# Four stages in flight and a new order of every engine in a six-layer attention and feed-forward kernel

**Trace summary.** The page is one execution under the profiler, slowest core; times in us unless marked ns, Lnnn a source line. Parts: engine busy times, 40 slices in busy tenths (PEclk is TensorE's granted clock), DMA queues, the critical chain, the costliest instruction groups (busy, mean ns, idle before and its releaser), DMA issues.

```text
span 2209.6 us, 97293 instructions
## 1 busy us (share of the span) xinstructions
PE 2097.1 (95%) x43488; PEld 1360.0 (62%) x43621; DVE 1617.6 (73%) x2715; ACT 957.1 (43%) x1608; POOL 1206.5 (55%) x1337
## 2 busy tenths in 40 slices
PE   4899999999999999999999999999999899999997
PEld 2566666666666666666666666666666654545553
DVE  4888888888888888888888888888888422424333
ACT  1455555555455554545555554545455211111100
POOL 3776676767766676767767677666777200000000
PEclk9999999999999999999999999999999759999868
DMA  3001011010110001110111100110100000000000
GB/s 103 32 23 41 32 61 51 32 41 23 69 51 32 32 32 61 47 46 23 41 56 45 42 32 37 55 51 32 41 32 32 31 1 1 5 1 5 0 5 5
DMA packets 22504, 76.39 MB, mean 35 GB/s; under 512 B 3537, under 2 KB 5074, under 8 KB 21842
## 3 DMA queue, kind: packets, MB, share of 16 engines
q1 hardware_dynamic: 22098, 70.30, 8.4%
HBM read 18.91 MB, written 1.05 MB: 9 GB/s over the span
## 4 chain that ended last, share of the span: by engine, by line
PE 89%; DVE 5%; issue 3%; ACT 2%; POOL 1%; SPq 0%; DMA 0%; DVEq 0%; POOLq 0%
PE big L435 25%; PE big L487 14%; PE big L444 8%; PE low L501 8%; PE low L541 7%; PE big L688 7%; PE big L463 7%; PE big L693 4%; PE low L551 3%; PE big L457 2%; ACT gates L859 2%; DVE hist L1115 1%; PE low L516 1%; PE low L510 1%; DVE new_part L1113 1%
## 5 line engine op out<-in xcount | busy, mean ns | idle before, releaser
L435 PE MATMUL big<-wqkv_s,x 128*128 128x512 f32 x1152 | 567.7, 623 | 13.9 <-issue 7.6
L328 POOL TENSOR_TENSOR rot<-rot 128x1024 f32<-128x1024 f32 x192 | 453.2, 2360 | 197.2 <-DVE rot L962 197.2
L347 POOL TENSOR_TENSOR rot<-rot,rn 128x1024 f32<-128x1024 f32 x192 | 365.2, 1902 | 11.3
L487 PEld LDWEIGHTS big<-v,probT 32*32 32x32 f32 x24576 | 269.8, 104 | 144.1 <-issue 140.1
L487 PE MATMUL big<-v,probT 32*32 32x64 f32 x24576 | 337.5, 223 | 16.5 <-issue 11.9
L435 PEld LDWEIGHTS big<-wqkv_s,x 128*128 128x128 f32 x1152 | 202.9, 192 | 203.8 <-issue 176.2
L961 DVE TENSOR_TENSOR rot<-big,tab 128x1024 f32<-128x1024 f32 x192 | 231.9, 1208 | 89.9 <-ACT sq L756 83.3
L756 ACT ACTIVATE sq<-big 128x1024 f32<-128x1024 f32 x192 | 196.3, 1022 | 224.1 <-PE big L435 224.1
L1112 DVE SCALAR_TENSOR_TENSOR kept_part<-gates,hist 128x8 f32<-128x8 f32 x256 | 42.9, 168 | 276.7 <-ACT gates L859 270.2
L688 PEld LDWEIGHTS big<-hist,cellh 128*128 128x128 f32 x1024 | 159.1, 215 | 134.8 <-DVE hist L1115 127.5
L353 POOL TENSOR_TENSOR prob<-prob,rs 128x1024 f32<-128x1024 f32 x96 | 182.6, 1902 | 104.4 <-DVE rs L990 104.3
(11 more groups left out here) (121 smaller groups left out, 2726.7 us busy)
## 6 DMA issues: line engine op xcount, KB each, us to landing
kT<-kT SPq DMA_DIRECT2D x48, 512.0 KB, 3.0
v<-v SPq DMA_DIRECT2D x48, 512.0 KB, 2.9
wqkv_s<-wk SPq DMA_DIRECT2D x6, 512.0 KB, 4.5
wqkv_s<-wq SPq DMA_DIRECT2D x6, 512.0 KB, 3.5
wqkv_s<-wv SPq DMA_DIRECT2D x6, 512.0 KB, 3.5
wo_s<-wo SPq DMA_DIRECT2D x6, 512.0 KB, 3.5
w_s<-w SPq DMA_DIRECT2D x6, 341.0 KB, 3.4
w_s<-w SPq DMA_DIRECT2D x6, 192.0 KB, 2.6
```

The source lines that it names most:

```text
L328: pool.tensor_tensor(rot[:, buf, :], rot[:, buf, :], rot2[:, buf, :], ALU.add).then_inc(s["add_" + name], 1)
L347: pool.tensor_tensor(kv_order(rot[:, buf, :]), kv_order(rot[:, buf, :]), rn[:, t, :].unsqueeze(2).broadcast_to([P, HEADS, DH]), ALU.mult). ...
L435: mm = pe.matmul(big[:, slot, 512 * half:512 * half + 512], x[:, g, 2 * c + w].rearrange("p b i -> p (b i)"), wqkv_s[:, INNER * k + 512 * ...
L487: mm = pe.matmul(big[32 * row:32 * row + 32, slot, 256 * b + 64 * q:256 * b + 64 * q + 64], probT[32 * b:32 * b + 32, w, h % 2, h // 2, ha ...
```

**Old kernel.**

| | before |
|---|---|
| time, median of 3 runs | 2211.94 us (2211.8 to 2215.86) |
| time of the profiled execution | 2211.61 us |
| its span in the profile | 2209.6 us |
| TensorE busy (PE, matmul) | 2097.1 us, 95% |
| VectorE busy (DVE) | 1617.6 us, 73% |
| GpSimd busy (POOL) | 1206.5 us, 55% |
| ScalarE busy (ACT) | 957.1 us, 43% |
| chain that ended last | PE 89%, DVE 5%, issue 3%, ACT 2%, POOL 1% |

**Task.**

```python
def l2norm(t):
    return t / jnp.maximum(jnp.linalg.norm(t, axis=-1, keepdims=True), 1e-12)

def attn_layer(x, Wqkv, qs, ksc, Wo):
    q, k, v = jnp.split(x @ Wqkv, 3, -1)           # then split into 16 heads of 64
    q = l2norm(q) * qs
    k = l2norm(k) * ksc
    q = q * cos * scale + rotate_half(q) * sin * scale
    k = k * cos * inv + rotate_half(k) * sin * inv
    return local_attention(q, k, v) @ Wo           # softmax over 64 keys, masked

def ffn_layer(x, g, bln, W1, b1, W2, b2):
    xn = (x - mu) / jnp.sqrt(var + 1e-05) * g + bln
    a, gate = jnp.split(xn @ W1 + b1, 2, -1)
    return a * jax.nn.gelu(gate, approximate=False) @ W2 + b2

for i in range(6):
    x = attn_layer(shift_tokens(x), ...) + x
    x = ffn_layer(shift_tokens(x), ...) + x
```

**Change tried.** Units pass through four stages instead of three: a, b, t and now z, one iteration later, which holds the output projection and the feed-forward part. Unit a is projected (K0, Q0, K1, Q1) and K0 and Q0 are turned; unit b has its scores, the turns of K1 and Q1 and the projection of V; unit t has its attention. The loops run N + 3 iterations instead of N + 2. The scores of a window are taken in one piece, the attention of window 0 in two halves and that of window 1 in one run, and the lists of all five engines are reordered. VectorE's second reduction for the floor goes: ScalarE takes relu(sum - 1e-24), GpSimd adds 1e-24 again, and ScalarE's logarithm gets the floor as a bias. The lists of ScalarE, GpSimd and the DMA queue, reordered in the same way, are left out here.

```diff
                  "add_K0 add_Q0 add_K1 add_Q1 scaled_K0 scaled_Q0 scaled_K1 scaled_Q1 "
@@ -212,7 +214,7 @@
 
         def stages(i):
 
-            return [u if 0 <= u < N else None for u in (i, i - 1, i - 2)]
+            return [u if 0 <= u < N else None for u in (i, i - 1, i - 2, i - 3)]
 
         def by_window(ap):
...
             pool.memset(consts[:, 1:2], 1e-5)
@@ -331,10 +338,13 @@
             def newton(name, u):
 
                 t = ORDER.index(name)
+                pool.wait_ge(s["over_" + name], after(u))
+                pool.tensor_tensor(ssf[:, t, :], over[:, t, :], floor[:], ALU.add).then_inc(s["n0_" + name], 1)
                 pool.wait_ge(s["ex_" + name], after(u))
                 pool.tensor_tensor(rr[:, t, :], r0[:, t, :], r0[:, t, :], ALU.mult).then_inc(s["n1_" + name], 1)
+                pool.wait_ge(s["n0_" + name], after(u))
                 pool.wait_ge(s["n1_" + name], after(u))
-                pool.tensor_tensor(rr[:, t, :], rr[:, t, :], ss[:, t, :], ALU.mult).then_inc(s["n2_" + name], 1)
+                pool.tensor_tensor(rr[:, t, :], rr[:, t, :], ssf[:, t, :], ALU.mult).then_inc(s["n2_" + name], 1)
                 pool.wait_ge(s["n2_" + name], after(u))
                 pool.tensor_tensor(rr[:, t, :], three_halves[:], rr[:, t, :], ALU.subtract).then_inc(s["n3_" + name], 1)
...
         @block.tensor
@@ -474,7 +484,7 @@
                 g = UNITS[u][2]
                 if first == 0 and part == 0:
                     pe.wait_ge(s[f"probT{w}"], after(u))
-                    pe.wait_ge(s[f"cp_V{w}"], after(u))
+                    pe.wait_ge(s["cp_V0"], after(u))
                     if w == 0:
                         pe.wait_ge(v_kept[g], 16 * (u // NG + 1))
                 if first == 1 and part == 0:
@@ -556,91 +566,79 @@
                 return u is not None and (u == 0 or UNITS[u - 1][0] != UNITS[u][0])
 
             pe.wait_ge(ready, 2)
-            for i in range(N + 2):
-                a, b, t = stages(i)
+            for i in range(N + 3):
+                a, b, t, z = stages(i)
+                if z is not None:
+                    project_out(z)
+                if b is not None:
+                    pe.wait_ge(s["sq_Q1"], after(b))
+                    pe.wait_ge(s["rope_Q1"], after(b))
+                    scores(0, 2, 0, b)
+                    scores(0, 2, 1, b)
+                if t is not None:
+                    attend(0, 0, 0, 0, t)
+                    attend(0, 0, 0, 1, t)
+                if z is not None:
+                    centre(z)
+                    if starts(z):
+                        biases(z)
+                if b is not None:
+                    pe.wait_ge(s["cp_Q0"], after(b))
+                    turn("K1", 1, b)
+                if t is not None:
+                    attend(0, 0, 1, 0, t)
+                    attend(0, 0, 1, 1, t)
+                if z is not None:
+                    variance(z)
                 if a is not None:
                     if a >= UPL:
                         pe.wait_ge(s["x_ready"], after(a - UPL))
+                    pe.wait_ge(s["sub0"], after(a - 1))
+                    project("K0", 2, a)
                     pe.wait_ge(s["cp_K1"], after(a - 1))
-                    project("K0", 2, a)
+                    project("Q0", 1, a)
                 if t is not None:
+                    pe.wait_ge(s["oT0"], after(t))
+                    attend(1, 0, 0, 0, t)
+                    attend(1, 0, 0, 1, t)
+                    attend(1, 0, 1, 0, t)
                     attend(1, 0, 1, 1, t)
-                if a is not None:
-                    pe.wait_ge(s["sub0"], after(a - 1))
-                    project("Q0", 1, a)
-                if b is not None:
-                    pe.wait_ge(s["oT1"], after(b - 1))
-                    turn("Q1", 0, b)
-                if t is not None:
-                    project_out(t)
                 if b is not None:
                     if a is not None:
                         pe.wait_ge(s["sq_K0"], after(a))
                         pe.wait_ge(s["rope_K0"], after(a))
                     else:
-                        pe.wait_ge(s["cp_K1"], after(b))
+                        pe.wait_ge(s["sub0"], after(b))
+                    turn("Q1", 2, b)
+                if z is not None:
+                    widen(1, z)
+                    widen(0, z)
+                if b is not None:
+                    pe.wait_ge(s["cp_Q1"], after(b))
                     scores(1, 2, 0, b)
-                if a is not None:
-                    pe.wait_ge(s["cp_Q1"], after(a - 1))
-                    project("V0", 0, a)
-                if b is not None:
                     scores(1, 2, 1, b)
+                    pe.wait_ge(s["oT1"], after(b - 1))
+                    project("V1", 0, b)
                 if a is not None:
                     pe.wait_ge(s["sq_Q0"], after(a))
                     pe.wait_ge(s["rope_Q0"], after(a))
-                    project("V1", 1, a)
-                    pe.wait_ge(s["cp_V0"], after(a))
-                    project("K1", 0, a)
-                    pe.wait_ge(s["cp_V1"], after(a))
-                    turn("K0", 1, a)
-                if b is not None:
-                    pe.wait_ge(s["sub1"], after(b))
-                    attend(0, 2, 0, 0, b)
-                if t is not None:
-                    centre(t)
-                    if starts(t):
-                        biases(t)
-                if b is not None:
-                    attend(0, 2, 0, 1, b)
-                if t is not None:
-                    variance(t)
-                if b is not None:
-                    attend(0, 2, 1, 0, b)
-                if a is not None:
+                    project("K1", 1, a)
+                if z is not None:
+                    widen(2, z)
+                if a is not None:
+                    pe.wait_ge(s["sub1"], after(a - 1))
+                    turn("K0", 2, a)
+                if b is not None:
+                    pe.wait_ge(s["cp_V1"], after(b))
+                    project("V0", 0, b)
+                if z is not None:
+                    narrow(z)
+                if a is not None:
+                    pe.wait_ge(s["cp_K0"], after(a))
+                    project("Q1", 2, a)
                     pe.wait_ge(s["sq_K1"], after(a))
                     pe.wait_ge(s["rope_K1"], after(a))
-                    project("Q1", 0, a)
-                    pe.wait_ge(s["cp_K0"], after(a))
                     turn("Q0", 1, a)
-                if b is not None:
-                    attend(0, 2, 1, 1, b)
-                if t is not None:
-                    widen(0, t)
-                if a is not None:
-                    pe.wait_ge(s["cp_Q0"], after(a))
-                    scores(0, 1, 0, a)
-                if t is not None:
-                    widen(1, t)
-                if a is not None:
-                    scores(0, 1, 1, a)
-                if t is not None:
-                    widen(2, t)
-                if b is not None:
-                    if a is not None:
-                        pe.wait_ge(s["sq_Q1"], after(a))
-                        pe.wait_ge(s["rope_Q1"], after(a))
-                    else:
-                        pe.wait_ge(s["cp_Q1"], after(b))
-                    attend(1, 0, 0, 0, b)
-                if a is not None:
-                    pe.wait_ge(s["oT0"], after(a - 1))
-                    turn("K1", 2, a)
-                if b is not None:
-                    attend(1, 0, 0, 1, b)
-                if t is not None:
-                    narrow(t)
-                if b is not None:
-                    attend(1, 0, 1, 0, b)
 
             def input_part(k, blk, half):
 
@@ -758,8 +756,11 @@
 
             def norms(name, u):
                 t = ORDER.index(name)
-                act.wait_ge(s["ssc_" + name], after(u))
-                act.activation(lg[:, t, :], ss[:, t, :], ACT.Ln, scale=float(2 ** 20)).then_inc(s["ln_" + name], 1)
+                act.wait_ge(s["ss_" + name], after(u))
+                act.activation(over[:, t, :], ss[:, t, :], ACT.Relu, bias=consts[:, 3:4]).then_inc(s["over_" + name], 1)
+                act.wait_ge(s["over_" + name], after(u))
+                act.activation(lg[:, t, :], over[:, t, :], ACT.Ln, bias=consts[:, 4:5],
+                               scale=float(2 ** 20)).then_inc(s["ln_" + name], 1)
                 act.wait_ge(s["ln_" + name], after(u))
                 act.activation(r0[:, t, :], lg[:, t, :], ACT.Exp, bias=consts[:, 0:1],
...
                 act.wait_ge(k_kept[g], 16 * (L * NC + 1))
@@ -967,11 +975,8 @@
             def sums(name, u):
                 t, buf = ORDER.index(name), "KQ".index(name[0])
                 dve.wait_ge(s["sq_" + name], after(u))
-                dve.tensor_reduce(ss_floor[:, t, :, 0], kv_order(sq[:, buf, :]), AX.X,
-                                  ALU.add).then_inc(s["ss_" + name], 1)
-                dve.wait_ge(s["ss_" + name], after(u))
```

(171 more changed lines are left out.)

**Estimate beforehand.** TensorE was taken to bound the layers: a gain of 0.7 us a unit, 32 us over 45 full iterations, less 17 us for longer filling and draining, gave 2197 us, between 2150 and 2240; chance of faster 0.6.

**Effect.** Run time went up by 12.3%.

The changed kernel takes 2486.36 us (2473.67 to 2505.87, 4 runs) against 2213.9 us of the kernel before in the same comparison: a ratio of 1.1227, 95% interval 1.1178 to 1.1276. The forecast was 2197 us.

The account below looks back on a forecast made before the run.

Parts of the forecast that it names:

- the bound and the waits for others: Layer stage: TensorE bounds it, busy 592.51 of 600 us; each engine's result is ready 0.6 us or more before TensorE asks.
- moving the work on the norm's floor from VectorE to ScalarE and GpSimd: Layers: four small maxima a unit leave VectorE, work is added to ScalarE and GpSimd; claimed to be off TensorE's path.
- fewer changes of shape are a gain: TensorE's succession in a unit: 19 runs of like shape instead of 28, 0.1 us gained on each of nine changes.
- take back 0.2 us of issue stalls: TensorE in each unit: 0.2 us of issue stalls set against the gain from joined runs, leaving 0.7 us a unit.
- 10.7 us of issue in 18 places of the attention: Trace of the kernel before: TensorE's visible idle in the layers was mostly issue, so the change can fill few gaps.
- a lone run of 128 attention matmuls: Trace of the kernel before: 86 matmuls took 1.08 us, then issue stopped the run; visible idle 0.2 us.
- The way to the other side: 256 tiny matmuls in a row, twice a unit, outrun instruction supply: 0.6 us net loss a unit, about 2250 us; slower 0.3.
- The fourth stage: Start and end of the layers: a fourth stage makes filling and draining longer, 17 us added, estimated as half a unit's length.

**Why the prediction was wrong.**

The forecast was 2197 us, 15 us faster; measured were 2486.36 us, 272 us slower.

- **The main cause: TensorE ran out of instructions.** They come to it in packets of 256 (a run with 36,864 instructions fewer had 144 packets fewer); where one packet lies between two stops, these are at best 3.39 us apart. In the changed order a run of 128 tiny matmuls with their 128 weight loads uses up a packet in 1.41 us, and such runs follow closely on one another: the busiest 10 us hold 816 matmuls and loads, against 704 before. TensorE stood still for 198.2 us in 156 places of the layers, against 12.7 us before. 155 of these stops fall, to within one instruction, on the same place in every 256 of its instructions, and end 1.2 to 1.6 us after a packet has landed. With every two tiny matmuls of scores and attention made one of double width (half the instructions there, as many columns, the same order and waits; every second head then gets its neighbour's queries or probabilities), the stops went to 1.7 us and the kernel took 2023.09 us. The same replacement in the kernel before gave 2066.35 us. So with the supply out of the way the new order is 43 us faster, and the supply of instructions cost it some 316 us: the replacement saved 463 us in it and 147 us in the old order. Joining the runs in the kernel before, with nothing of the fourth stage, cost as much as the whole change: 2496.04 us. The Trainium skill says of this, on "Advanced Engine Details and Errata", section "ISA Cache", that a line is 16 KB or 256 instructions and that there are only two lines (beside 128 KB for TensorE, which would be more). The size agrees with the packets; the number of lines no run here shows.

- **Right: the bound and the waits for others.** The forecast said that TensorE bounds the layers, that moving the work on the norm's floor from VectorE to ScalarE and GpSimd is off the path, and that every result would be there in time. In the changed kernel the largest wait of TensorE for another engine in the layers is 3.2 us, once, and all of them sum to 15.8 us, against 13.7 before. No run altered the floor alone, so its own worth is not measured.

- **Right in kind, but not isolated: fewer changes of shape are a gain.** The forecast put 0.1 us on each of nine runs of like matmuls that the new order saves in a unit. With half the instructions the unit of the new order takes 31.07 us and that of the old one 32.44: 1.37 us, 0.15 us for each of the nine. Counted by the part of the array that a matmul uses (128 rows, 64*32 or 32*32) the trace has 14 changes fewer in a unit, 11 against 25, so 0.10 us each. The Trainium skill, "TensorEngine Tiling (Array Packing)", section "Key Properties", says that a change of the tiling mode drains the engine; the gain is in line with that, but it is the difference of the two orders as wholes.

- **The step that failed: "take back 0.2 us of issue stalls" a unit.** Measured were 3.9 us a unit (198.2 less 12.7, over 48). The trace of before had the sign of it: 10.7 us of issue in 18 places of the attention, and a lone run of 128 attention matmuls, where the layers drain, that stopped after 86. The prediction priced them as a small tax. They were the same stops, in a kernel that ran just below its limit: no 10 us in 1,500 us of its layers hold more than 704 matmuls and loads, and packets of 254 in 3.39 us are 749 in 10 us, an estimate. The pieces of 64 between larger matmuls looked like overhead; they were what spread the instructions out.

- **A second term was missing: the clock.** Behind a stop TensorE can be slow. The granted clock over 1,500 us of the layers was 0.90 against 0.99; behind a stop of 2.03 us it was 0.50, and eight transposes took 1.91 us against 1.04 at a clock of 1.00. The two levels are 1.2 and 2.4 GHz, says the Trainium skill on "TensorE: Matmul & The Clock Gate", section "What's actually happening"; the granted shares of 0.50 and 1.00 agree with that. A unit became 5.44 us longer, of which 3.9 are stops; if the gain of 1.37 us from the order is counted too, the clock took about 2.9 us a unit, an estimate by subtraction.

- **The way to the other side was named, and its price was wrong.** The prediction had long rows of tiny matmuls outrunning the supply at 0.6 us net loss a unit, some 2250 us. The mechanism was right, the loss was 5.44 us a unit. It was priced by the idle that the trace showed once (0.2 us), not by the rate at which packets come.

- **The fourth stage.** Filling and draining were put at 17 us. With half the instructions, and so nearly without stops, the first output projection comes 12 us later in the new order (112.74 against 100.74 us) and the time from the last output projection to the recurrent cell is 2.2 us longer: 14 us. With stops the first one comes 24 us later than in the kernel before.

**What to carry to other kernels.**

Count instructions as a resource: where an engine works through tiny matmuls, each with its weight load, compare how many it takes in any 5 to 10 us with what arrives (here 256 in some 3.4 us), and not only its mean over the kernel. "Issue" waits in the middle of a run, at whole multiples of one count, were this limit here, and short pieces between large matmuls may be there to keep below it. What helped in these runs is fewer, wider instructions or the same ones spread out. The wider ones here give every second head a neighbour's operands, so they show the cause and are no replacement as they stand. Putting runs together is worth some 0.1 us for each change of shape saved, while a single stop was 1.3 us in the mean and up to 2.5 us.

**What the runs showed of the hardware.**

- Stops can cost more than their length, by the slower clock behind them: with the runs joined in the kernel before, 184.4 us of stops (12.7 without) and some 36 us of new waits for VectorE and ScalarE went with 282 us more up to the start of the cell (1777.65 to 2059.64 us), at a granted clock of 0.92 in the layers against 0.99. Not every stop slows it: across one of 1.13 us in the changed kernel the clock stayed at 1.00.
- A pair of 64-column matmuls costs more than one of 128 columns on these tiles: 128 records of scores held TensorE for 1.41 us, 64 of double width for 1.09 us.
- The recurrent cell, whose code no run touched, took 421 to 443 us in the profiled executions (span less its start), at granted clocks of 0.90 to 0.82. A difference of some 20 us between two of these kernels may come from there, so the starts of the cell are the better measure of the layers.
